# Norm of the attention output: one token tile after the other, or three in flight with ScalarE sharing the passes

### Which function is being tuned?

```python
x = _layernorm(x + attn(x, Wq, Wk, Wv, Wo, b_o, rel_k, rel_v))   # the part in question
x = _layernorm(x + ffn(x, w1, conv_w, conv_b, w2))

def _layernorm(x, eps=1e-5):
    m = mean(x, -1); v = var(x, -1)
    return (x - m) / sqrt(v + eps)

def act_quant(x):                        # first step of ffn, on the normed x
    scale = 127.0 / clip(max(abs(x), -1), 1e-05)
    return clip(round(x * scale), -128, 127) / scale
```

### Which lines change?

Normalising and scaling by the quantisation factor become ScalarE activations (Identity with a scale and a bias for each token). VectorE's program is reordered: in round i it takes the inverse deviation of tile i-1, the quantisation of tile i-2, the sum and statistics of tile i, and the maximum and scale of tile i-1. There are five x buffers in place of three and two qtmp buffers in place of one; bias and first two x tiles are loaded before the last pair of the attention has ended, and the convolution's weights after the stage instead of before it.

```diff
-        self.xr = [at("xr%d" % i, D, F32, o_a + o * K) for i, o in enumerate((24, 0, 4))]
-        self.bob = at("bob", D, F32, o_a + 28 * K)
+        self.xr = [at("xr%d" % i, D, F32, o) for i, o in enumerate(
+            (o_w + 4 * K, o_w + 8 * K, o_a, o_a + 4 * K, o_a + 8 * K))]
+        self.bob = at("bob", D, F32, o_w)
-        self.qtmp = at("qtmp", D, F32, o_a + 8 * K)
-        self.xq = at("xq", 2 * D, BF16, o_a + 12 * K)
+        self.qtmp = at("qtmp", 2 * D, F32, o_a + 12 * K)
+        self.xq = at("xq", 2 * D, BF16, o_a + 20 * K)
...
     def sp_oproj(self, e):
         s = self.sem
-        e.wait_ge(s["av"], NPAIR)
-        e.dma_start(out=self.bob[:, :], in_=bass.AP(self.bo_in, 0, [[0, 128], [1, D]])).then_inc(s["bo_in"], 16)
-        for tt in range(3):
-            e.dma_start(out=self.xr[tt][:, :],
-                        in_=self.x_in[tt * 128:(tt + 1) * 128, :]).then_inc(s["xr_in%d" % tt], 16)
         for m in range(3):
             e.wait_ge(s["w_out%d" % m], 16 * ((66 - m) // 3))
-        e.dma_start(out=self.cw[:, :], in_=self.cw_in[:, :]).then_inc(s["cwb_in"], 16)
-        e.dma_start(out=self.cbi[:, :], in_=self.cb_in[:, :]).then_inc(s["cwb_in"], 16)
+        e.dma_start(out=self.bob[:, :], in_=bass.AP(self.bo_in, 0, [[0, 128], [1, D]])).then_inc(s["bo_in"], 16)
+        self.sp_x(e, 0)
+        self.sp_x(e, 1)
+        e.wait_ge(s["av"], NPAIR)
+        for tt in range(2, 5):
+            self.sp_x(e, tt)
         e.wait_ge(s["nrm"], NPAIR)
...
         for tt in range(NT):
-            e.wait_ge(s["n1"], 9 * tt + 6)
...
+            m = tt % 5
+            e.wait_ge(s["xh"], tt + 1)
+            e.dma_start(out=self.x1_d[tt * 128:(tt + 1) * 128, :], in_=self.xr[m][:, :]).then_inc(s["x1_out%d" % m], 16)
+            e.wait_ge(s["xq1"], tt + 1)
             e.dma_start(out=self.xqt[:, :].rearrange("p (k t) -> p k t", t=S)[:, :, tt * 128:(tt + 1) * 128],
                         in_=self.xq[:, tt % 2 * D: tt % 2 * D + D], transpose=True).then_inc(s["xqt%d" % (tt % 2)], 16)
...
+            if tt + 5 < NT:
+                e.wait_ge(s["x1_out%d" % m], 16 * (tt // 5 + 1))
+                self.sp_x(e, tt + 5)
+        e.wait_ge(s["xb"], NT)
+        e.dma_start(out=self.cw[:, :], in_=self.cw_in[:, :]).then_inc(s["cwb_in"], 16)
+        e.dma_start(out=self.cbi[:, :], in_=self.cb_in[:, :]).then_inc(s["cwb_in"], 16)
...
+    def dve_sum1(self, e, tt):
+        s = self.sem
+        x = self.xr[tt % 5][:, :]
+        e.wait_ge(s["o_ps"], tt + 1)
+        e.wait_ge(s["xb"], tt + 1)
+        e.tensor_add(x, self.pss[tt % 3][:, :], x).then_inc(s["z"], 1)
+        e.wait_ge(s["z"], tt + 1)
+        e.bn_stats(self.st1(tt, 0, 6), x[:, 0:512])
+        e.bn_stats(self.st1(tt, 6, 6), x[:, 512:1024]).then_inc(s["bn"], 1)
+        e.wait_ge(s["bn"], 2 * tt + 1)
+        e.bn_aggr(self.st1(tt, 12, 2), self.st1(tt, 0, 12).rearrange("p (a c) -> p a c", c=6)).then_inc(s["bn"], 1)
+
+    def dve_inv1(self, e, tt):
+        s = self.sem
+        e.wait_ge(s["sd1"], tt + 1)
+        e.reciprocal(self.st1(tt, 15), self.st1(tt, 14)).then_inc(s["n1"], 1)
+        e.wait_ge(s["n1"], 5 * tt + 1)
+        e.scalar_tensor_tensor(self.st1(tt, 16), self.st1(tt, 12), -1.0, self.st1(tt, 15), ALU.mult,
+                               ALU.mult).then_inc(s["n1"], 1)
+
+    def dve_scale1(self, e, tt):
+        s = self.sem
+        e.wait_ge(s["xh"], tt + 1)
+        e.tensor_reduce(self.st1(tt, 17), self.xr[tt % 5][:, :], axis=AX, op=ALU.max,
+                        apply_absolute_value=True).then_inc(s["n1"], 1)
+        e.wait_ge(s["n1"], 5 * tt + 3)
+        e.tensor_scalar(self.st1(tt, 18), self.st1(tt, 17), 1e-5, 1.0 / 127.0, ALU.max, ALU.mult).then_inc(s["n1"], 1)
+        e.wait_ge(s["n1"], 5 * tt + 4)
+        e.tensor_scalar(self.st1(tt, 20), self.st1(tt, 18), self.sw[:, 0:1], None, ALU.mult)
+        e.reciprocal(self.st1(tt, 19), self.st1(tt, 18)).then_inc(s["n1"], 1)
+
+    def dve_quant1(self, e, tt):
+        s = self.sem
+        e.wait_ge(s["qt1"], tt + 1)
+        if tt >= 2:
+            e.wait_ge(s["xqt%d" % (tt % 2)], 16 * (tt // 2))
+        e.tensor_scalar(self.xq[:, tt % 2 * D: tt % 2 * D + D], self.qtmp[:, tt % 2 * D: tt % 2 * D + D], RND_C,
+                        self.st1(tt, 20), ALU.subtract, ALU.mult).then_inc(s["xq1"], 1)
+
     def dve_norm1(self, e):
...
+        for i in range(NT + 2):
+            if 1 <= i <= NT:
+                self.dve_inv1(e, i - 1)
+            if i < NT:
+                if i >= 2:
+                    e.wait_ge(self.sem["n1"], 5 * (i - 1))
+                    self.dve_quant1(e, i - 2)
+                    e.wait_ge(self.sem["xq1"], i - 1)
+                self.dve_sum1(e, i)
+            elif i >= 2:
+                self.dve_quant1(e, i - 2)
+            if 1 <= i <= NT:
+                self.dve_scale1(e, i - 1)
+
+    def act_norm1(self, e):
+
+        s = self.sem
+        for i in range(NT + 1):
+            if i >= 1:
+                x = self.xr[(i - 1) % 5][:, :]
+                e.wait_ge(s["n1"], 5 * (i - 1) + 2)
+                e.activation(x, x, AF.Identity, bias=self.st1(i - 1, 16), scale=self.st1(i - 1, 15)).then_inc(s["xh"], 1)
+            if i < NT:
+                e.wait_ge(s["bn"], 2 * i + 2)
+                e.activation(self.st1(i, 14), self.st1(i, 13), AF.Sqrt, bias=self.epsc[:, :]).then_inc(s["sd1"], 1)
+            if i >= 1:
+                e.wait_ge(s["n1"], 5 * i)
+                e.wait_ge(s["xh"], i)
+                if i >= 3:
+                    e.wait_ge(s["xq1"], i - 2)
+                e.activation(self.qtmp[:, (i - 1) % 2 * D: (i - 1) % 2 * D + D], self.xr[(i - 1) % 5][:, :], AF.Identity,
+                             bias=self.rndc[:, :], scale=self.st1(i - 1, 19)).then_inc(s["qt1"], 1)
```

More of the change, by code:

```diff
@@ L142, in _sbuf @@
         self.sw = at("sw", 10, F32)
-        self.st = at("st", 24, F32)
+        self.st = at("st", 2 * 22, F32, nc.lookup_mloc(self.gk).addr)
+        self.rndc = at("rndc", 1, F32)
         self.q2 = at("q2", 20, F32)
@@ L232, in dve_consts @@
         e.memset(self.epsc[:, :], 1e-5)
+        e.memset(self.rndc[:, :], RND_C)
         e.memset(self.gk[:, 191:192], 0.0)
@@ L843, in gp_oproj, with sp_x @@
         for tt in range(NT):
-            x = self.xr[tt % 3][:, :]
-            e.wait_ge(s["xr_in%d" % (tt % 3)], 16 * (tt // 3 + 1))
+            x = self.xr[tt % 5][:, :]
+            e.wait_ge(s["xr_in%d" % (tt % 5)], 16 * (tt // 5 + 1))
             e.tensor_add(x, x, self.bob[:, :]).then_inc(s["xb"], 1)
+    def sp_x(self, e, tt):
+        e.dma_start(out=self.xr[tt % 5][:, :],
+                    in_=self.x_in[tt * 128:(tt + 1) * 128, :]).then_inc(self.sem["xr_in%d" % (tt % 5)], 16)
     def sp_oproj(self, e):
         s = self.sem
-        e.wait_ge(s["av"], NPAIR)
-        e.dma_start(out=self.bob[:, :], in_=bass.AP(self.bo_in, 0, [[0, 128], [1, D]])).then_inc(s["bo_in"], 16)
-        for tt in range(3):
-            e.dma_start(out=self.xr[tt][:, :],
-                        in_=self.x_in[tt * 128:(tt + 1) * 128, :]).then_inc(s["xr_in%d" % tt], 16)
         for m in range(3):
             e.wait_ge(s["w_out%d" % m], 16 * ((66 - m) // 3))
-        e.dma_start(out=self.cw[:, :], in_=self.cw_in[:, :]).then_inc(s["cwb_in"], 16)
-        e.dma_start(out=self.cbi[:, :], in_=self.cb_in[:, :]).then_inc(s["cwb_in"], 16)
+        e.dma_start(out=self.bob[:, :], in_=bass.AP(self.bo_in, 0, [[0, 128], [1, D]])).then_inc(s["bo_in"], 16)
[4 more added lines that the diff above has]
+            self.sp_x(e, tt)
         e.wait_ge(s["nrm"], NPAIR)
@@ L863, in sp_oproj @@
         for tt in range(NT):
-            e.wait_ge(s["n1"], 9 * tt + 6)
-            e.dma_start(out=self.x1_d[tt * 128:(tt + 1) * 128, :],
-                        in_=self.xr[tt % 3][:, :]).then_inc(s["x1_out%d" % (tt % 3)], 16)
-            e.wait_ge(s["n1"], 9 * tt + 9)
+            m = tt % 5
+            e.wait_ge(s["xh"], tt + 1)
+            e.dma_start(out=self.x1_d[tt * 128:(tt + 1) * 128, :], in_=self.xr[m][:, :]).then_inc(s["x1_out%d" % m], 16)
+            e.wait_ge(s["xq1"], tt + 1)
             e.dma_start(out=self.xqt[:, :].rearrange("p (k t) -> p k t", t=S)[:, :, tt * 128:(tt + 1) * 128],
                         in_=self.xq[:, tt % 2 * D: tt % 2 * D + D], transpose=True).then_inc(s["xqt%d" % (tt % 2)], 16)
[L870 to L873, removed]
+            if tt + 5 < NT:
[4 more added lines that the diff above has]
+        e.dma_start(out=self.cbi[:, :], in_=self.cb_in[:, :]).then_inc(s["cwb_in"], 16)
     def pe_oproj(self, e):
@@ L888, in pe_oproj @@
             m.then_inc(s["o_ps"], 1)
-    def dve_norm1(self, e):
[L891 to L924, removed]
@@ new lines, in st1 @@
+    def st1(self, tt, i, n=1):
+        return self.st[:, tt % 2 * 22 + i:tt % 2 * 22 + i + n]
+    def dve_sum1(self, e, tt):
+        s = self.sem
+        x = self.xr[tt % 5][:, :]
+        e.wait_ge(s["o_ps"], tt + 1)
[6 more added lines that the diff above has]
```

(8 more changed lines are left out.)

### What did one profiled run look like?

One profiled execution on the slowest core, in us unless ns is written; L12 is line 12 of the kernel. 1 busy time (PEld: TensorE's weight loads), 2 busy tenths in 40 slices (PEclk: granted clock), 3 DMA queues, 4 the chain that ended last, 5 costly groups with the idle time before them and its releaser, 6 DMA issues.

```text
span 2217.3 us, 38207 instructions; the slowest of 8 cores (2206.5 to 2217.3 us)
## 1 busy us (share of the span) xinstructions
PE 1812.9 (82%) x11842; PEld 751.3 (34%) x11842; DVE 1437.1 (65%) x2496; ACT 965.6 (44%) x1705; POOL 616.5 (28%) x366
## 2 busy tenths in 40 slices
PE   4996499999999999999999998545668967867856
PEld 1442133333433433333333433212223423333322
DVE  1356457667666676666666653885778678778672
ACT  0344256666666666666666663002322312312300
POOL 2000006999999989930000001220000000000000
PEclk9998589999999999999999999776869978979978
DMA  9988424655756657633223326443000103103131
GB/s 161 193 236 241 111 54 77 127 119 120 129 107 123 129 104 124 122 68 56 58 45 56 54 28 166 142 142 101 0 0 29 39 10 114 38 1 114 38 104 57
DMA packets 248059, 207.15 MB, mean 93 GB/s; under 512 B 193977, under 2 KB 214458, under 8 KB 247354
## 3 DMA queue, kind: packets, MB, share of 16 engines
q1 hardware_dynamic: 216762, 150.17, 29.2%
q0 software_dynamic: 31104, 54.54, 12.7%
HBM read 143.31 MB, written 52.96 MB: 89 GB/s over the span
## 4 chain that ended last, share of the span: by engine, by line
PE 55%; DVE 18%; issue 9%; DMA 9%; ACT 5%; SPq 2%; another core or an unknown queue 1%; DVEq 0%; ACTq 0%; POOL 0%; POOLq 0%
PE pss L440 8%; PE psc L502 7%; PE pss L974 6%; DMA wst<-w_in 6%; PE pss L456 5%; PE pss L991 5%; PE pss L419 5%; PE psm L508 5%; PE pss L448 3%; DVE acc L1115 3%; PE pss L476 2%; DVE h L1093 2%; PE pss L477 2%; PE psc L991 2%; ACT pt L576 2%
## 5 line engine op out<-in xcount | busy, mean ns | idle before, releaser
L576 ACT ACTIVATE pt<-pss 128x512 bf16<-128x512 f32 x1024 | 559.9, 596 | 336.6 <-PE pss L456 335.7
L659 DVE TENSOR_REDUCE mx<-pss 128x1 f32<-128x512 f32 (+4 forms) x688 | 381.3, 584 | 163.8 <-PE pss L419 102.5
L656 DVE TENSOR_REDUCE mx<-pss 128x1 f32<-128x512 f32 (+4 forms) x576 | 321.5, 583 | 178.7 <-PE pss L424 95.3
L974 PE MATMUL pss<-xqt,w1q 128*128 128x512 bf16 x1024 | 261.1, 413 | 104.7 <-DVE h L1093 104.6
L1041 ACT ACTIVATE h<-pss,cbi,cw 128x512 f32<-128x512 f32 x128 | 98.7, 776 | 418.4 <-PE pss L974 361.5
L440 PE MATMUL pss<-qt,kt 64*128 64x512 bf16 x1024 | 255.3, 386 | 18.3 <-ACT pt L576 12.5
L419 PE MATMUL pss<-kt,qt 64*128 64x512 bf16 x1024 | 239.1, 388 | 32.1 <-DMA cb<-f_d 13.4
L991 PE MATMUL pss<-w2s,xq 128*128 128x512 fp8e4 x768 | 217.2, 393 | 27.9 <-DVE y L1163 13.0
L761 POOL TENSOR_SCALAR wst<-wst 128x1024 f32<-128x1024 f32 x64 | 232.1, 3627 | 10.6 <-POOL wst L759 10.6
L456 PE MATMUL pss<-mrow,sel 64*128 64x512 bf16 (+3 forms) x1392 | 222.1, 325 | 0.0
L508 PE MATMUL psm<-pt,onesb 128*64 128x512 bf16 x1024 | 198.4, 384 | 0.0
(11 more groups left out here) (169 smaller groups left out, 2395.9 us busy)
## 6 DMA issues: line engine op xcount, KB each, us to landing
wst<-w_in SPq DMA_DIRECT2D x64, 512.0 KB, 5.5
wst<-w_in POOLq DMA_DIRECT2D x64, 512.0 KB, 5.4
w2s<-w2q_d SPq DMA_DIRECT2D x32, 512.0 KB, 3.6
f_d<-fbuf SPq DMA_DIRECT2D x64, 192.0 KB, 2.2
cb<-f_d SPq DMA_DIRECT2D x64, 192.0 KB, 5.9
u_d<-pw SPq DMA_DIRECT2D x64, 192.0 KB, 4.7
xr<-x_in SPq DMA_DIRECT2D x16, 512.0 KB, 3.9
x_d<-xr SPq DMA_DIRECT2D x16, 512.0 KB, 2.6
```

What stands on the lines that cost most here:

```text
L576: e.activation(self.pt[:, o:o + 512], self.ebank(j), AF.Exp).then_inc(s["e_done"], 1)
L656: r = e.reduce_max(self.mx[:, o + c:o + c + 1], b[:, 0:k], axis=AX)
L659: r = e.reduce_max(self.mx[:, n:n + 1], b[:, k:512], axis=AX)
L974: m = e.matmul(self.f1bank(f), self.w1q[:, kc * DH + hc * 128: kc * DH + hc * 128 + 128], self.xqt[:, kc * S + b * 512: kc * S + b * 512 + ...
```

### What were the times without the change?

| | |
|---|---|
| median of 3 runs | 2228.92 us (2220.1 to 2256.71) |
| the profiled execution's own time | 2218.85 us |
| its span, slowest core (all: 2206.5 to 2217.3) | 2217.3 us |
| busy: PE, DVE, ACT, POOL | 82%, 65%, 44%, 28% |
| first addition of the stage (L898) starts | 1364.42 us |
| last addition of the stage starts | 1505.8 us |
| first matmul of the feed-forward (L1021) starts | 1517.54 us |

### Did it help?

The edit saved 0.93% of the run time.

The changed kernel takes 2202.13 us (median of 20 runs) against 2224.55 us for the kernel before (20 runs): a ratio of 0.9907, with a 95% interval of 0.9895 to 0.992. It means about 20.7 us less (0.0093 x 2224.55), not the 35 us of the prediction, and the time lies 0.1 us above the predicted range.

A forecast was written before the change was run, and what follows sets the result against it. VectorE's serial program was taken to bound the stage; 32 us from the intervals and 4 to 5 at the head, less about 1 at the last tile, made about 35 us of 2222, so 2187 us, between 2176 and 2202.

The forecast's parts named there:

- VectorE's serial program: Stage of the change: VectorE's work, 9.43 us a tile, sets the pace, so what the stage saves moves the end.
- TensorE kept ahead: Stage's matmuls: TensorE needs 3.9 us a tile, some 5.2 at the later granted clock, less than VectorE's about 7.3.
- 15 x 2.1 = 32 us in the intervals: Between the additions of the sixteen tiles: fifteen intervals each get 2.1 us shorter, saving 32 us.
- the head: Start of the stage: with bias and x loaded early, the first addition starts near 1360 us, saving 4 to 5 us.
- the tail: End of the stage: the last tile's own chain gets about 1 us longer by the handovers.
- its term for GpSimd in the new program: Each tile of the changed stage: only "a little for GpSimd" was added in reaching about 7.3 us a tile.
- the old scaling pass: VectorE's program in each tile: removing this pass saves about 1.35 us on the mean and 0.2 of handover.
- The wait for ScalarE: Before tile i-2's quantisation: ScalarE's pass and two handovers, 0.5 us hidden by another tile's inverse, leave 0.7 us uncovered.
- the forecast's 7.3: Changed stage: a tile takes about 7.3 us, from VectorE's remaining work, the ScalarE wait and a little for GpSimd.
- the 6.5 that were left for it: VectorE's program in each tile: 6.5 us remain after normalising, scaling and the square-root wait are gone.
- The pass itself: ScalarE's pass between a tile's scale and its quantisation: about 1.06 us, with a handover on each side.
- The way to a slower end: Feed-forward of 700 us: a denser stage lowers TensorE's granted clock, running 6% slower, giving back 42 us, for 2232 us.

### Why was the prediction right or wrong?

The forecast had the direction and the place right: VectorE's serial program for each tile bounded the stage, the interval between the additions of two tiles fell, and the end moved by what the stage saved (20.6 us of the stage in the traces, 20.7 in the times). TensorE kept ahead, as it said: on the page's core VectorE waited for a tile of Wo only once, at the start. It expected about 35 us less and 2187 us; measured were 2202.13 us against 2224.55, a ratio of 0.9907. The predicted 15 x 2.1 = 32 us in the intervals was 21.6 us, and that is the main error; the head gave 2.2 us for a forecast of 4 to 5, and the tail cost 3.2 for a forecast of 1.

**The main cause: GpSimd's bias addition still blocks one VectorE pass in many tiles; the collision moved, it did not leave.** The step of the forecast that failed is its term for GpSimd in the new program. It took the old scaling pass at its collided mean (about 1.35 us; 1.48 over all eight cores, where it needs 0.75), booked all of it as saved, and left "a little for GpSimd", 0.1 us a tile, where the traces have 0.75. The quantising pass is of the same kind, a `tensor_scalar` that reads a float32 tile in SBUF and writes to SBUF, and it took over the collisions: 1.46 us on the mean of the cores instead of 0.75, so 7.95 us an interval instead of 7.20. With GpSimd's addition only held back until the quantising pass is over, and no work removed, the interval was 7.20 us on all eight cores and the kernel took 2185.01 us, a ratio of 0.9849. With the addition cut to 8 of 1024 columns, the rest of the bias left out, it took 2185.79 us, the same ratio. In the old kernel the same cut gave 0.9943 and brought the interval from 9.39 to 8.55 us. So the collision costs 11.3 us after the change (15 x 0.75) and 12.6 us before it (15 x 0.84), and a forecast that had left it in place would have been some 10 us smaller. That the two sums are so near is chance: before, GpSimd held up 98 VectorE passes of the eight cores for 1.0 us each; after, it holds up 47 for 1.9 us each, since its addition now starts 0.2 us ahead of the pass on the mean and not 1.1 us.

Why it hits here is in the timing of the loads. In the changed program SyncE issues the next x load behind the transpose of a tile, just after the quantising pass, and the next quantising pass mostly begins 5.15 us after that issue, whether the pass before it was held up or not. So what decides is how soon the load lands and GpSimd begins: sooner than that, and VectorE is held up. On core 0 GpSimd begins mostly 4.5 to 5.0 us after the issue, and eleven passes in a row are held up. In its timeline in the kernel after, SPq is SyncE's queue, which issues the load:

```profile
1410.56 0.52 SPq L852 DMA_DIRECT2D xr<-x_in  x1
...
1415.29 2.35 POOL L849 TENSOR_TENSOR xr<-xr,bob 128x1024 f32<-128x1024 f32 x1 [6.68 <-DMA xr<-x_in]
...
1415.71 2.49 DVE L940 TENSOR_SCALAR xq<-qtmp,st 128x1024 bf16<-128x1024 f32 x1 [1.30 <-ACT qtmp L974]
...
1419.60 0.53 SPq L852 DMA_DIRECT2D xr<-x_in  x1
```

GpSimd starts 0.42 us ahead, and VectorE's pass ends 0.56 us after it. On core 6 GpSimd mostly began 5.3 us or more after the issue, late enough; only two passes were held up, and its interval was 7.45 us. Why the loads take longer on one core than on another no run here shows.

**The wait for ScalarE was mis-sized, and luck hid it.** The forecast put 0.7 us for the scaling pass that ScalarE hands back; VectorE's wait before the quantising pass was 1.30 us. The interval without collision still came to 7.20 us, near the forecast's 7.3, because a second term was off the other way: beside that wait VectorE's program takes 5.9 us (7.20 less 1.30), not the 6.5 that were left for it. Part of that is the old scaling pass, which took 1.51 us on the mean of the page's core and not 1.35; part is that instructions overlap where the next one belongs to another tile, as the maximum that starts at 1471.88 us in the rows below, before the last tile's statistics end at 1471.96. How the 0.6 us divides between them was not measured. The pass itself was priced at 1.06 us after one with constant operands and took 1.24 us with a scale and a bias for each token. The Trainium skill, "ScalarE: Activation LUTs", section "What ACT_TABLE_LOAD costs", gives 186 ns and 0.833 ns a column, and about 93 ns more for each such operand; for 1024 columns and two operands that is an estimate of 1.23 us, and the trace has 1.226 to 1.240. The estimate from the page would have been the better price. With the scaling pass back on VectorE the kernel took 2191.75 us, a ratio of 0.9871, part of it because collisions took less in the traced execution; the hand-over itself is worth some 4.6 us by a sum from the traces (7.20 us an interval against 6.89, both without collision).

**The tail was mis-sized.** The forecast gave the last tile 1 us more by the hand-overs; from the last addition to the feed-forward it went from 11.8 to 15.0 us, 3.2 us more, and it stayed 15.0 in both variants without collisions. The last tile's own chain queues behind the tile before it on both engines. In the timeline of the kernel after, core 6:

```profile
1469.03 1.22 DVE L909 TENSOR_TENSOR xr<-pss,xr 128x1024 f32<-128x1024 f32 x1 [0.24 <-DVE xq L940]
...
1471.88 1.19 DVE L927 TENSOR_REDUCE st<-xr 128x1 f32<-128x1024 f32 x1
...
1473.92 1.24 ACT L974 ACTIVATE qtmp<-xr,rndc,st 128x1024 f32<-128x1024 f32 x1 [1.58 <-DVE st L919]
1475.07 1.23 ACT L965 ACTIVATE xr<-xr,st 128x1024 f32<-128x1024 f32 x1
...
1476.40 1.22 DVE L927 TENSOR_REDUCE st<-xr 128x1 f32<-128x1024 f32 x1 [0.31 <-ACT xr L965]
...
1478.47 1.24 ACT L974 ACTIVATE qtmp<-xr,rndc,st 128x1024 f32<-128x1024 f32 x1 [2.17 <-DVE st L933]
1479.88 0.75 DVE L940 TENSOR_SCALAR xq<-qtmp,st 128x1024 bf16<-128x1024 f32 x1 [1.62 <-ACT qtmp L974]
```

The statistics of the last tile are complete at 1471.96, but the maximum of the tile before (1471.88) and ScalarE's scaling of it (1473.92) go first, so that the last tile is normalised only at 1475.07. The order that fills the middle of a pipeline puts the neighbour's steps in front of the last tile's.

**The head was mis-sized.** 4 to 5 us were expected from the early loads of bias and x; the first addition came 2.2 us sooner after the first matmul (7.5 to 5.3 us on the mean). The forecast took the one core on the page, where the first addition came 8.4 us after the first matmul, and let the first tile's matmuls take 3.9 us, a quarter of the 15.66 us of the first four tiles. The first tile takes 5.0 to 5.3, at a granted clock between its levels of 1.2 and 2.4 GHz (0.5 and 1.0). The first two of these rows are the window of the first tile, on core 0 before and core 6 after, the third is core 6 behind it; behind the busy times of PE, PEld (weight loads), DVE, ACT and POOL the three numbers at the end are the granted clock, the DMA engines' share and GB/s:

```profile
1356.00:1361.00 5.00, 5.00 (x16) 1.97 (x17) 0.00 (x0) 0.00 (x0) 0.00 (x0) 0.66 0.80 211
...
1352.00:1357.30 5.30, 5.25 (x18) 2.12 (x19) 0.00 (x0) 0.00 (x0) 2.94 (x3) 0.70 0.95 288
1357.30:1380.00 22.70, 18.61 (x84) 8.02 (x83) 16.06 (x31) 8.15 (x9) 6.12 (x3) 0.98 0.93 278
```

The way to a slower end, a lower granted clock in the feed-forward, did not come in the trace: from the feed-forward's first matmul to the end the cores took 697.9 us on the mean before and 694.3 after.

### What carries over to other kernels?

When a pass is moved off VectorE, price the removed pass at its undisturbed time and ask where GpSimd's instruction goes next: if another VectorE pass of the same kind remains, it inherits the collision. A wait that starts GpSimd beside a VectorE instruction that it doesn't disturb (here an addition from PSUM and the statistics) cost nothing and gave more than half of what the whole change had given. In a software pipeline, walk the last item through the order by itself, since the neighbour's steps stand in front of it.

### What did the runs show of the hardware that had not been expected?

- The order of the start decides by all or nothing: 2.49 us instead of 0.75 for a VectorE pass that began 0.42 us behind GpSimd's addition, and 0.75 us unchanged for one that began 0.14 us ahead of it, with 0.47 us more for GpSimd (2.82 against 2.35).
- It isn't only wide passes that are held up. A `scalar_tensor_tensor` on one value a partition, 0.16 us in the median, took 2.34 us when it started 0.01 us behind GpSimd's addition.
- A few tenths of a microsecond in a load's landing decide 2 us of VectorE's time: the cores of one execution, with one program and equal shapes, had intervals from 7.45 to 8.53 us, as 2 to 11 of their passes were held up, and with GpSimd's start tied to VectorE all eight were within 0.01 us of 7.20.
